# Wider value products in the first self attention, and gates carried across partitions by TensorE, in a four-layer transformer on eight cores

## The chip, the cores and the metric

The kernel runs as one launch on the 8 cores of one Trainium2 chip. The metric is the device time in microseconds of the slowest core: the median of three runs, 1077.08 us for the kernel before (1076.63 to 1122.62). In the traces a span runs from a core's first instruction to its last.

## The reference

Two sequences of 1024 tokens of 256 features go through four transformer layers, with 16 heads of 16 features. A condition vector gives each modulated normalisation its shift and scale, and each gated branch a gate: one number for each feature, the same for all tokens. A context of 154 rows is attended across.

```
x = x + gate_sa * self_attention(mod_ln(x))          # layer 0: all 1024 keys, softmax
x = x + cross_attention(ln(x), context)              #   154 keys
x = x + gate_ff * mlp_gelu(mod_ln(x))
x = x + g_msa * window_attention(mod_ln(x))          # layer 1: windows of 128 tokens
x = x + g_mca * topk_cross_attention(mod_ln(x))      #   best 16 of 154 keys
x = x + g_mlp * mlp_swiglu(mod_ln(x))
x = x + cross_attention(ada_ln(x), ada_ln(context))  # layer 2
x = x + gate_a * self_attention(mod_ln(x))           # layer 3, as layer 0 with other forms
x = x + cross_attention(ln(x), ln(context))
x = x + gate_m * mlp_gelu_tanh(mod_ln(x))
```

## The kernel before

Four cores share a sequence without exchanging anything. The program alternates eight token stages (normalise, project, multiply by weights, split into bf16 parts) with seven attentions. Up to the cross attention of layer 2 each core computes all 1024 tokens of its sequence; from the self attention of layer 3 on it takes only its own 256 queries.

Each engine has its own instruction stream, and the order of each stream is written out by hand: for TensorE (PE) `pe_token` and `pe_attention`, for ScalarE `act_token` and `act_attention`, for VectorE `dve_*`, for GpSimd `pool_*`, and for SyncE, which issues most DMAs, `sp_token`, `sp_attention` and `load_branches`. Streams meet only at semaphores, so an instruction that waits holds back all behind it on its engine. The items of a token stage come from a planner, `TokenOrder`, which lists them in the order in which all engines walk them; each product into one of four PSUM banks gets a number there (`lin`), and `lin_full` and `lin_free` count those.

**First self attention.** It goes through 8 halves, each of 512 queries and 4 heads (4 units of heads, 2 blocks of queries). A half first needs the row maxima of its scores, from 32 max tiles of 128 queries by 512 keys: PE writes them into a ring of two PSUM banks (L1300), VectorE reduces each (L1857), and a tile waits until the tile two before it is reduced. The maxima are split into bf16 parts (L1878, L1881), turned by PE (L1320), copied by ScalarE (L1703) and put by a small DMA (for this attention from ScalarE's queue, L1708, on other attentions from SyncE's, L1127) among the query rows, so that the exponent products come out with the maximum taken off. Then 16 steps `e` follow: two exponent products of 512 columns (L1335), the exponential on ScalarE (L1721) into a ring of four `probs` buffers, and value products (L1377), which multiply the probabilities of 128 keys with values and a column of ones. A step's max tiles belong to the next halves: one stands ahead of the step's value products and one behind them. Seven halves carry such tiles (the seventh 24 of them), the eighth none. `turn_raw` (L1549), `turn_norm` (L1557) and `turn_max` (L1320) stand at steps 3, 6 and 12; VectorE normalises the half before (L1830, L1832) behind `turn_raw`.

A value product goes into 32 of the 128 partitions, one strip for each head. Two steps give the probabilities of one tile of 128 keys for 4 heads. In each odd step four products take the first 256 queries of a key tile, in the step after it four take the other 256; for the first key tile four products of 512 stand at step 4 instead. The next half's step 0 and step 1 hold the last of them.

**Gates.** A modulation is computed with its features along the partitions (`mod`, one column for each 128 features); a gate is needed as a row repeated on every partition (`branch_gate`). `store_gates` (L1148) writes the columns to DRAM as 4-byte elements, 14 DMAs of 128 elements in all: 4 as attention 0 begins, 6 at its fifth half, 4 in attention 1. `load_branches` waits for them (L1159) and loads them as broadcast rows, with the branch's bias. GpSimd then multiplies weights and bias by the gate. All these issues stand in SyncE's queue, ahead of the next loads of queries (L1031) and weights (L496).

**The rest of the context values.** Of the 154 context rows, 128 fill one tile; the values of the other 26 are multiplied by PE into partitions 0 to 31 (L2077), copied out by ScalarE (L2123), and for layers 0, 2 and 3 brought by 12 DMAs (L1995) into four strips of 32 partitions, as `v_ctx_rest`. SyncE waits for these ahead of the loads of the later layers' modulation weights (L1209), on whose arrival GpSimd runs a long pass (L1224). This happens beside the max tiles of the first half.

Of the kernel before, what the change touches and what calls it, by code (L numbers as in the profile page):

```python
# [26 lines left out]
P = 128  # L27
B, N, D, H, HD = 2, 1024, 256, 16, 16
S, SP = 154, 160
SR = S - P  # L30
# [144 lines left out]

class TokenOrder:
# [5 lines left out]
    def __init__(self):  # L182
# [4 lines left out]
        for s, st in enumerate(TOKEN_STAGES):  # L187
# [19 lines left out]
            for t in range(len(phases) + CH - 1):  # L207
                for c in range(CH):
# [57 lines left out]
                    items.append(it)  # L266
            self.stages.append(items)
# [3 lines left out]
def build_program(nc, ins, out):  # L271
# [3 lines left out]
    with ctx:  # L275
# [13 lines left out]
        gate_rows = nc.dram_tensor("gate_rows", (MT, P), F32, kind="Internal").ap()  # L289
# [43 lines left out]
        def bf(ap):  # L333
# [69 lines left out]
        v_rest = weights[1][0:32, KV_WORDS:KV_WORDS + len(KV) * D].rearrange("p (l h e) -> p l h e", l=len(KV), e=HD)  # L403
# [19 lines left out]
        kc_full, vc_full, vc_ready, rest_placed = (sem(n) for n in ("kc_full", "vc_full", "vc_ready", "rest_placed"))  # L423
# [11 lines left out]
        gates_stored, branch_loaded, bias_gated, weights_gated, x_biased = (  # L435
            sem(n) for n in ("gates_stored", "branch_loaded", "bias_gated", "weights_gated", "x_biased"))
# [180 lines left out]
        def late_split(s):  # L617

            last = order.stages[s][-1]
            return last if last["kind"] == "q" and last["t0"] else None  # L620
# [49 lines left out]
        def pe_token(pe, s, attention_tail):  # L670
# [21 lines left out]
            for n_item, it in enumerate(order.stages[s]):  # L692
# [11 lines left out]
                if kind in ("proj", "down"):  # L704
# [7 lines left out]
                    for t in range(nt):  # L712
# [54 lines left out]
        def act_token(act, s):  # L767
# [336 lines left out]
        def sp_attention(sp, s):  # L1104
# [36 lines left out]
        GATES = [b[3] for s in range(STAGES) for b in branches(s) if b[3]]  # L1141

        def store_gates(sp, layer):

            for which, tile in GATES:
                if which == layer:
                    for at in range(MOD0[which] + tile, MOD0[which] + tile + KT):
                        sp.dma_start(gate_rows[at:at + 1, :].rearrange("k p -> p k"), mod[:, at:at + 1]).then_inc(gates_stored, 16)  # L1148
                        gates_issued[0] += 1

        gates_issued = [0]
        branch_rows = [0]
        for s in range(STAGES):
            branch_rows.append(branch_rows[-1] + sum(2 if gate else 1 for _, _, _, gate in branches(s)))

        def load_branches(sp, s):
            if s > 1:
                sp.wait_ge(x_biased, biased_tiles(s - 1))
            sp.wait_ge(gates_stored, 16 * gates_issued[0])  # L1159
            for i, _, bname, gate in branches(s):  # L1160
# [27 lines left out]

        def pool_gating(pool, s, piece):

            pool.wait_ge(branch_loaded, 16 * branch_rows[s + 1])
            if piece[0] == "bias":
# [75 lines left out]
        def pe_attention(pe, s, beside=None):  # L1268
# [1036 lines left out]
```

## Time and profile before

| | |
|---|---|
| median of three runs, lowest, highest | 1077.08, 1076.63, 1122.62 us |
| profiled execution, its own time | 1078.45 us |
| its span on the slowest core, core 7 | 1076.6 us |
| spans of cores 0 to 7 | 1069.9, 1058.0, 1060.1, 1074.0, 1073.6, 1062.1, 1062.3, 1076.6 us |
| core 7 busy: PE, VectorE, ScalarE, GpSimd | 906.3, 651.1, 528.2, 258.0 us |
| value products (L1377), 960 | 80.5 us busy, 409 ns each |
| max tiles (L1300), 320 | 132.2 us busy, 418 ns each |
| reduces of max tiles (L1857), 320 | 212.6 us busy, 690 ns each |
| mean DMA rate; packets, of them under 512 B | 65 GB/s; 46663, 13930 |

Durations and waits are read from the profiled execution, which is 1.37 us longer than the median. Where a line names several engines: PE is TensorE's products, PEld its weight loads, DVE is VectorE, ACT ScalarE, POOL GpSimd, SP SyncE, and SPq or ACTq the DMA-issuing queue of an engine. `x8` counts weight loads and products together in the chain of waits.

### The profile page before, as it was taken

To read this page: it belongs to the slowest core of one execution; us is meant where nothing else is said; L and a number is where in the kernel's file an instruction comes from. 1 tells how busy PE (TensorE), PEld (TensorE's weight loads), DVE (VectorE), ACT (ScalarE), POOL (GpSimd) and SP (SyncE) were. 2 spreads that over 40 slices of the span, in tenths; PEclk is the share of its full clock that TensorE was granted. 3 is DMA by queue.
4 is the path that set the end of the run, shared out by engine and by line. 5 is a ranking of instruction groups with operands and counts; after the bars stand their busy time and mean duration, and the time that the engine had idled before them with its cause. 6 is when DMAs were issued, how large, how long until landed. Compare 5 with 4: busy or idle time off the path is not lost.

```text
span 1076.6 us, 16568 instructions; the slowest of 8 cores (1058.0 to 1076.6 us)
## 1 busy us (share of the span) xinstructions
PE 906.3 (84%) x5536; PEld 450.6 (42%) x5536; DVE 651.1 (60%) x1916; ACT 528.2 (49%) x926; POOL 258.0 (24%) x324
## 2 busy tenths in 40 slices
PE   3989699999975789997786888879998788899577
PEld 1632233333241245665553444445646234434235
DVE  5988488888074442145558999975123665684231
ACT  2525366666732453234547878872111365347232
POOL 4511900800010042021215434643000121210020
PEclk9878899999996899997896565558999699889658
DMA  8574204000033700028203530000000420550110
GB/s 247 159 158 129 35 16 85 16 2 1 2 89 53 185 25 1 1 75 223 70 10 113 168 98 8 2 1 1 1 0 15 137 61 14 160 159 2 41 38 10
DMA packets 46663, 70.17 MB, mean 65 GB/s; under 512 B 13930, under 2 KB 35058, under 8 KB 45810
## 3 DMA queue, kind: packets, MB, share of 16 engines
q1 hardware_dynamic: 45958, 68.96, 24.0%
q8 instruction: 45, 0.74, 0.3%
q14 instruction: 40, 0.33, 0.1%
q10 hardware_dynamic: 620, 0.15, 0.1%
HBM read 52.46 MB, written 14.62 MB: 62 GB/s over the span
## 4 chain that ended last, share of the span: by engine, by line
PE 58%; DVE 18%; issue 9%; DMA 5%; ACT 5%; SPq 3%; POOL 1%; ACTq 0%; DVEq 0%; POOLq 0%
PE ps L738 9%; PE ps L720 9%; PE ps L1300 8%; PE ps L1377 6%; PE ps L750 6%; PE ps L1335 5%; DVE work L1860 3%; PE ps L1416 3%; DMA work<-work 2%; DVE work L1857 2%; DVE work L1935 2%; DVE work L1941 2%; ACT work L1721 2%; PE ps L759 2%; PE ps L1305 2%
## 5 line engine op out<-in xcount | busy, mean ns | idle before, releaser
L1721 ACT ACTIVATE work<-ps 128x1024 f32<-128x1024 f32 (+1 forms) x232 | 222.2, 984 | 171.9 <-PE ps L1377 59.4
L1857 DVE TENSOR_REDUCE work<-ps 128x1 f32<-128x512 f32 x320 | 212.6, 690 | 45.3 <-PE ps L1300 43.3
L1300 PE MATMUL ps<-work 96*128 96x512 bf16 x320 | 132.2, 418 | 9.8 <-DVE work L1857 8.1
L644 POOL TENSOR_TENSOR work<-work,minus_half 128x2 f32<-128x2 f32 (+1 forms) x36 | 26.1, 728 | 403.7 <-DVE work L856 403.7
L1860 DVE TENSOR_REDUCE work<-ps 128x2 f32<-128x308 f32 x144 | 62.5, 475 | 63.6 <-PE ps L1305 61.3
L738 PE MATMUL ps<-work,weights 128*128 128x512 f32 (+1 forms) x224 | 95.1, 587 | 2.7 <-ACT work L779 2.7
L1335 PE MATMUL ps<-work 98*128 98x512 bf16 x256 | 79.2, 391 | 10.3 <-DMA work<-work 8.8
L882 DVE TENSOR_TENSOR x<-x,ps 128x512 f32<-128x512 f32 (+1 forms) x34 | 21.7, 639 | 98.6 <-PE ps L720 98.2
L1377 PE MATMUL ps<-work,v_ones 128*32 128x256 f32 (+1 forms) x960 | 80.5, 409 | 0.6 <-ACT work L1721 0.6
L750 PE MATMUL ps<-work,weights 128*128 128x512 f32 (+1 forms) x144 | 67.9, 625 | 9.7 <-ACT work L779 7.3
L1300 PEld LDWEIGHTS ps<-work 96*128 96x128 bf16 x320 | 31.0, 98 | 104.2 <-DVE work L1857 77.9
L1266 POOL TENSOR_TENSOR work<-work 128x308 f32<-128x308 f32 x64 | 53.5, 836 | 79.3 <-ACT work L1774 72.0
L1830 DVE RECIPROCAL work<-ps 128x16 f32<-128x16 f32 (+1 forms) x48 | 11.7, 244 | 99.2 <-PE ps L1549 99.2
L720 PE MATMUL ps<-weights,work 128*128 128x256 f32 x288 | 65.6, 390 | 2.5 <-ACTq L813 1.4
L738 PEld LDWEIGHTS ps<-work,weights 128*128 128x128 f32 x224 | 44.6, 200 | 50.8 <-issue 48.7
L635 POOL TENSOR_TENSOR work<-work 128x512 bf16<-128x512 f32 (+1 forms) x36 | 45.6, 1268 | 77.3 <-DVE work L844 77.3
L1683 ACT ACTIVATE o_t<-ps,small 64x256 f32<-64x256 f32 (+1 forms) x96 | 43.4, 452 | 37.1 <-PE ps L1557 36.1
L720 PEld LDWEIGHTS ps<-weights,work 128*128 128x128 f32 x288 | 55.7, 195 | 12.8 <-ACTq L813 2.8
L1305 PE MATMUL ps<-work 96*128 96x154 bf16 (+1 forms) x288 | 44.8, 269 | 19.0 <-DVE work L1860 5.6
L779 ACT ACTIVATE work<-ps,mod 128x512 f32<-128x512 f32 (+1 forms) x30 | 21.4, 765 | 76.2 <-PE ps L684 76.2
L1765 ACT ACTIVATE work<-ps,work 128x154 f32<-128x154 f32 x128 | 42.8, 386 | 20.7 <-DVE work L1941 20.4
L1597 PE MATMUL ps<-work 96*128 96x154 bf16 x128 | 25.7, 301 | 32.0 <-ACT work L1765 31.8
(136 smaller groups left out, 1577.3 us busy)
## 6 DMA issues: line engine op xcount, KB each, us to landing
q_parts<-work SPq DMA_DIRECT2D x20, 384.0 KB, 2.8
work<-q_parts SPq DMA_DIRECT2D x37, 192.0 KB, 3.4
work<-q_parts SPq DMA_DIRECT2D x37, 128.0 KB, 3.3
k_parts<-work SPq DMA_DIRECT2D x12, 384.0 KB, 2.5
work<-k_parts SPq DMA_DIRECT2D x24, 192.0 KB, 3.5
work<-k_parts SPq DMA_DIRECT2D x24, 128.0 KB, 3.5
work<-q_parts SPq DMA_DIRECT2D x37, 64.0 KB, 3.2
weights<-in_L_xcond_w_ada SPq DMA_DIRECT2D x1, 2304.0 KB, 10.6
```

The costliest lines, as they stand in the source:

```text
L635: nc.gpsimd.tensor_tensor(third, rest, second, ALU.subtract).then_inc(lo_ready, 1)
L720: last = nc.tensor.matmul(ps[:, n % 4, at * D:(at + 1) * D], src, w[:, k, :], start=(k == 0), stop=(k == ks - 1))
L738: last = nc.tensor.matmul(ps[:, n % 4, 0:W], w[:, k, mm * P:(mm + 1) * P], xt[it["xt"] % 2][:, k, 0:W], start=(k == 0), stop=(k == KT - 1))
L750: last = nc.tensor.matmul(ps[:, n % 4, 0:wq], w[:, k, col:col + P], xt[it["xt"] % 2][:, k, 0:wq], start=(k == 0), stop=(k == KT - 1))
L1266: nc.gpsimd.tensor_tensor(tk_prob(k % 2), tk_exp(k % 2), tk_rest[k % 2], ALU.subtract).then_inc(prob_ready, 1)
L1300: last = nc.tensor.matmul(dst, qs[0:R_PAIRS, j, t * P:(t + 1) * P], k_cols(a, u, R_PAIRS, j, kh * CW, CW), start=True, stop=True)
L1305: last = nc.tensor.matmul(dst[:, b * S:(b + 1) * S], qs[0:R_MAX, j, t * P:(t + 1) * P], k_cols(a, u, R_MAX, j, 0, S), start=True, stop=True)
L1335: last = nc.tensor.matmul(dst, k_cols(a, u, R_ALL, j, kt * P, P), qs[0:R_ALL, j, :], start=True, stop=True)
L1377: last = nc.tensor.matmul(out_bank[32 * j:32 * j + 32, cols], v_ones[:, kt, u * HG + j, :], pr[:, j % 2 * CW + cols.start:j % 2 * CW + col ...
L1721: nc.scalar.activation(dst, src, ACT.Exp, scale=SCALE).then_inc(exp_done, 1)
L1857: ins_ = nc.vector.tensor_reduce(rows_max[:, j, t, kh:kh + 1], src, AX.X, ALU.max)
L1860: ins_ = nc.vector.tensor_reduce(negs[:, jp * 2:jp * 2 + 2, t], src[:, 0:2 * S].rearrange("p (a s) -> p a s", a=2), AX.X, ALU.max, negate= ...
```

## The change

Three parts, with the rest of the program as it was.

1. In the first self attention the value products take 512 queries at once, four of them at each odd step from 3 on (key tiles 0 to 6), and those of key tile 7 at step 1 of the next half; even steps have none. A key tile's `pv_done` comes one step earlier.
2. The gates don't go through DRAM: `gate_across` multiplies the gate's column, broadcast as stationary matrix, with the identity, two fp32 products of 128 by 128 for each gate, which puts the gate as a row on all partitions of a PSUM bank. ScalarE copies it to `branch_gate`. The first gate is made beside the max tiles of the first half, behind the context pieces; the others are new items at the ends of token stages 1, 2, 3 (two of them), 5 and 6. `store_gates`, its waits and the loads of `branch_gate` are gone from SyncE; in attention 1 `load_branches` is issued two halves earlier.
3. The rest of the context values for layers 0, 2 and 3 is multiplied straight into the four strips of partitions (8 products of 64 columns for 2 of 256, 4 copies by ScalarE for 1); the 12 DMAs and their waits are gone.

```diff
+def branch_gates(s):
+    st = TOKEN_STAGES[s]
+    slots = [(0, st["proj"][2] if st["proj"] else None), (1, st["mlp"][5] if st["mlp"] else None)]
+    return [(slot, gate) for slot, gate in slots if gate]
...
+            gates = branch_gates(s + 1) if 0 < s < len(TOKEN_STAGES) - 1 else []
+            if gates:
+                items.append(dict(kind="gates", spec=("gates",), t0=0, nt=0, w=0, lin=n["lin"], gates=gates))
+                n["lin"] += len(gates)
...
+                if kind == "gates":
+                    for i, (_, gate) in enumerate(it["gates"]):
+                        n = it["lin"] + i
+                        lin_wait(pe, n)
+                        pe.wait_ge(mod_ready, MODULATED[gate[0]])
+                        gate_across(n % 4, gate).then_inc(lin_full, 1)
...
+                if kind == "gates":
+                    act.wait_ge(weights_gated, gated_count[s + 1])
+                    act.wait_ge(bias_gated, bias_count[s + 1])
+                    for i, (slot, _) in enumerate(it["gates"]):
+                        n = it["lin"] + i
+                        act.wait_ge(lin_full, n + 1)
+                        nc.scalar.activation(branch_gate[:, slot, :], ps[:, n % 4, 0:D], ACT.Copy).then_inc(lin_free[n % 4], 1)
...
-            branches_after = {1: 4}.get(s, 2 if late_split(s) else 0)
+            branches_after = 2 if late_split(s) else 0
             if s == 1:
                 sp.wait_ge(mod_ready, len(EARLY_ADA) + len(LATE_ADA))
-                store_gates(sp, "L3")
-            if s == 0:
-                store_gates(sp, "L0")
...
                     load_late_ada(sp, 4)
-                    store_gates(sp, "L1")
...
-            sp.wait_ge(gates_stored, 16 * gates_issued[0])
...
-                if gate:
-                    at = MOD0[gate[0]] + gate[1]
-                    row = gate_rows[at:at + KT, :].rearrange("k p -> (k p)").unsqueeze(0)
-                    sp.dma_start(branch_gate[:, i, :], row.to_broadcast([P, D])).then_inc(branch_loaded, 16)
...
+        def gate_across(bank, gate):
+            which, tile = gate
+            for k in range(KT):
+                at = MOD0[which] + tile + k
+                last = nc.tensor.matmul(ps[:, bank, k * P:(k + 1) * P], mod[:, at:at + 1].to_broadcast([P, P]), ident[:, :], start=True, stop=True)
+            return last
...
-                    kt, late = (e // 2, 0) if e % 2 else (e // 2 - 1, 1)
-                    if not late:
-                        pv_wait(p, e)
-                    cols = slice(late * CW // 2, (late + 1) * CW // 2)
+                    if e % 2 or e == 0:
+                        return
+                    kt = e // 2 - 1
+                    pv_wait(p, e - 1)
                     if kt == 0:
-                        if not late:
-                            return
                         pv_first(p)
-                        cols = slice(0, CW)
                     for j in range(HG):
                         pr = probs[(p * E + 2 * kt + j // 2) % NPR]
-                        last = nc.tensor.matmul(out_bank[32 * j:32 * j + 32, cols], v_ones[:, kt, u * HG + j, :],
-                                                pr[:, j % 2 * CW + cols.start:j % 2 * CW + cols.stop], start=(kt == 0), stop=(late == 1 and kt == NT - 1))
-                    if late:
-                        last.then_inc(pv_done, 2)
+                        last = nc.tensor.matmul(out_bank[32 * j:32 * j + 32, :], v_ones[:, kt, u * HG + j, :],
+                                                pr[:, j % 2 * CW:(j % 2 + 1) * CW], start=(kt == 0), stop=(kt == NT - 1))
+                    last.then_inc(pv_done, 2)
...
             def values_due(p, e):
-                if wide(a):
-                    at = e - lag
-                    if at >= 1:
-                        pv_step(p, at)
-                    elif p:
-                        pv_step(p - 1, E + at)
-                elif e >= lag:
-                    pv_step(p, e - lag)
+                if e:
+                    pv_step(p, e - 1)
                 elif p:
-                    pv_step(p - 1, E + e - lag)
+                    pv_step(p - 1, E - 1)
+                if wide(a) and e == 1 and p:
+                    pv_step(p - 1, E)
...
             if s == 0:
                 pe.wait_ge(kc_hi_ready, KC_TILES)
                 pe.wait_ge(vc_ready, 2 * len(KV))
+                pe.wait_ge(first_gate_ready, 1)
...
-            for l in REST_LAYERS:
-                for j in range(HG):
-                    sp.dma_start(v_ctx_rest[32 * j:32 * j + SR, l, :, j, 0:HD],
-                                 v_rest[0:SR, l, :, :].rearrange("p (u j) e -> p u j e", j=HG)[:, :, j, :]).then_inc(rest_placed, 16)
...
+                if i == 4 * len(KV):
+                    (_, gate), = branch_gates(1)
+                    pe.wait_ge(vc_ready, 2 * (len(KV) - 1))
+                    gate_across(2, gate).then_inc(first_gate_full, 1)
...
+                    for k in range(KT):
+                        of_head = w[:, k, D:2 * D].rearrange("p (u j e) -> p u j e", j=HG, e=HD)
+                        for j in range(HG):
+                            last = nc.tensor.matmul(ps[32 * j:32 * j + 32, 2 + l % 2, D:D + UNITS * HD], ctx_t[:, KV_CTX[l], k, at:at + rows],
+                                                    of_head[:, :, j, :], start=(k == 0), stop=(k == KT - 1))
...
+                for j in range(HG):
+                    rows = slice(32 * j, 32 * j + SR)
+                    last = nc.scalar.activation(v_ctx_rest[rows, l, :, j, 0:HD],
+                                                ps[rows, 2 + l % 2, D:D + UNITS * HD].rearrange("p (u e) -> p u e", e=HD), ACT.Copy)
+                last.then_inc(vc_ready, 1)
+            act.wait_ge(first_gate_full, 1)
+            nc.scalar.activation(branch_gate[:, 0, :], ps[:, 2, 0:D], ACT.Copy).then_inc(first_gate_ready, 1)
```

## Rows read from the trace of the kernel before

**Rows 1.** The page: its span, and one group of DMAs (count, KB, us to landing).
```profile
span 1076.6 us, 16568 instructions; the slowest of 8 cores (1058.0 to 1076.6 us)
...
q_parts<-work SPq DMA_DIRECT2D x20, 384.0 KB, 2.8
```

**Rows 2.** The cores' spans: one of the other long ones.
```profile
core 3: 1074.0 us, clock 0.854
```

**Rows 3.** PE's waits, 79 to 120 us (total, times, longest): core 7, then core 3.
```profile
PE ps L1335 <- DMA work<-work: 8.8, 1, 8.8
...
PE ps L1320 <- DVE work L1881: 4.8, 1, 4.8
PE ps L1335 <- DMA work<-work: 2.6, 2, 2.2
```

**Rows 4.** PE's waits, 306 to 362 us: cores 7, 3, 5.
```profile
PE ps L1349 <- DMA work<-work: 16.8, 1, 16.8
...
PE ps L1349 <- DMA work<-work: 15.1, 2, 10.5
...
PE ps L1349 <- DMA work<-work: 10.2, 2, 7.7
```

**Rows 5.** Waits of SyncE's DMA queue over the span, core 7.
```profile
SPq L1159 <- DMA gate_rows<-mod: 19.2, 1, 19.2
```

**Rows 6.** SyncE's timeline (start, us, line, tiles): core 7 three times, then core 6.
```profile
80.84 11.16 SPq L1995 DMA_DIRECT2D v_ctx_rest<-weights  x12
...
94.24 3.08 SPq L1148 DMA_DIRECT2D gate_rows<-mod  x4
...
339.46 1.76 SPq L1148 DMA_DIRECT2D gate_rows<-mod  x4
...
328.15 1.76 SPq L1148 DMA_DIRECT2D gate_rows<-mod  x4
```

**Rows 7.** Chain of waits (start, us, what), core 7: around the two stalls.
```profile
103.96 12.67 DMA work<-work
...
116.67 1.03 PE ps L1335 x2
...
328.58 10.74 DMA q_parts<-work
```

**Rows 8.** Chain of waits, core 7: steps 3 and 4, and a steady step, of one half.
```profile
149.50 0.70 DVE work L1857
...
150.34 0.38 PE ps L1300
150.72 0.44 PE ps L1549 x4
...
151.81 0.99 PE ps L1377 x8
...
163.25 0.57 PE ps L1377 x8
...
164.14 0.43 PE ps L1335 x2
164.58 0.22 PE ps L1300
```

**Rows 9.** DMA view, 105 to 117 us in 40 slices, core 7.
```profile
GB/s 59 23 0 0 0 0 0 0 0 0 0 0 0 0 0 0 0 0 0 0 0 0 0 0 0 0 0 0 0 0 0 0 0 0 0 0 0 0 0 0
```

**Rows 10.** GpSimd's timeline, core 3, in the first self attention (in brackets: idle before).
```profile
102.53 5.58 POOL L1224 TENSOR_TENSOR weights<-weights,work 128x2560 f32<-128x2560 f32 x1 [38.33 <-DMA weights<-in_L_xcond_w_ada]
```

**Rows 11.** ScalarE's timeline, core 7: one pair of exponentials in the eighth half.
```profile
291.87 1.94 ACT L1721 ACTIVATE work<-ps 128x1024 f32<-128x1024 f32 x2 [0.44 <-PE ps L1377]
```

**Rows 12.** Chain of waits, core 7: start of the top-k attention.
```profile
570.24 0.28 PE ps L1597 x4
```

**Rows 13.** ScalarE's timeline, core 7: copy of context values of a layer.
```profile
52.19 0.39 ACT L2121 ACTIVATE v_ctx<-ps 128x256 f32<-128x256 f32 x1 [1.60 <-PE ps L2077]
```

**Rows 14.** Windows, core 7: A:B, length, busy PE, PEld, DVE, ACT, POOL, PEclk, DMA share, GB/s.
```profile
70.00:76.00 6.00, 4.26 (x8) 0.72 (x7) 5.61 (x11) 0.00 (x0) 0.00 (x0) 0.50 0.94 218
```

More of the change, by code:

```diff
@@ L434, in build_program @@
         parts_stored = sems("parts_stored", SPLITS)
-        gates_stored, branch_loaded, bias_gated, weights_gated, x_biased = (
-            sem(n) for n in ("gates_stored", "branch_loaded", "bias_gated", "weights_gated", "x_biased"))
+        branch_loaded, bias_gated, weights_gated, x_biased = (
+            sem(n) for n in ("branch_loaded", "bias_gated", "weights_gated", "x_biased"))
+        first_gate_full, first_gate_ready = sem("first_gate_full"), sem("first_gate_ready")
         x_final, out_stored = sem("x_final"), sem("out_stored")
@@ L617, in late_split @@
         def late_split(s):
-            last = order.stages[s][-1]
+            last = [it for it in order.stages[s] if it["kind"] != "gates"][-1]
             return last if last["kind"] == "q" and last["t0"] else None
@@ L1139, in branches @@
             return found + ([(1, *st["mlp"][3:])] if st["mlp"] else [])
[L1141 to L1151, printed above, removed]
         branch_rows = [0]
         for s in range(STAGES):
-            branch_rows.append(branch_rows[-1] + sum(2 if gate else 1 for _, _, _, gate in branches(s)))
+            branch_rows.append(branch_rows[-1] + len(branches(s)))
         def load_branches(sp, s):
@@ L1158, in load_branches @@
                 sp.wait_ge(x_biased, biased_tiles(s - 1))
-            sp.wait_ge(gates_stored, 16 * gates_issued[0])
-            for i, _, bname, gate in branches(s):
+            for i, _, bname, _ in branches(s):
                 sp.dma_start(branch_bias[:, i, :], ins["branch_bias"][BRANCH_BIASES.index(bname):][0:1, :].to_broadcast([P, D]))\
                     .then_inc(branch_loaded, 16)
-                if gate:
-                    at = MOD0[gate[0]] + gate[1]
-                    row = gate_rows[at:at + KT, :].rearrange("k p -> (k p)").unsqueeze(0)
-                    sp.dma_start(branch_gate[:, i, :], row.to_broadcast([P, D])).then_inc(branch_loaded, 16)
         def biased_tiles(s):
@@ L1187, in ln_uses @@
             return max(it["ln"] + 1 for st in order.stages[:s + 1] for it in st if "ln" in it)
+        MODULATED = {"L0": len(EARLY_ADA), "L1": len(EARLY_ADA) + 2, "L3": len(EARLY_ADA) + len(LATE_ADA)}
+        def gate_across(bank, gate):
[4 more added lines that the diff above has]
+            return last
         def pool_gating(pool, s, piece):
             pool.wait_ge(branch_loaded, 16 * branch_rows[s + 1])
+            if piece[0] != "x" and s == 1:
+                pool.wait_ge(first_gate_ready, 1)
+            if piece[0] != "x" and s > 1:
+                it = order.stages[s - 1][-1]
+                for n in range(it["lin"], it["lin"] + len(it["gates"])):
+                    pool.wait_ge(lin_free[n % 4], n // 4 + 1)
             if piece[0] == "bias":
@@ L1459, in pe_attention @@
                         turn_max(p + 1)
-            for e in ((E - 2, E - 1, E) if lag == 2 else (E - 1,)):
-                pv_step(HV - 1, e)
+            pv_step(HV - 1, E if wide(a) else E - 1)
             return last_outputs(pe, s)
@@ L2075, in context_piece @@
                     pe.wait_ge(vc_ready, 2 * (l - 1))
-                for k in range(KT):
-                    last = nc.tensor.matmul(ps[0:rows, 2 + l % 2, t * D:(t + 1) * D], ctx_t[:, KV_CTX[l], k, at:at + rows],
-                                            w[:, k, D:2 * D], start=(k == 0), stop=(k == KT - 1))
+                if t == 0 or l not in REST_LAYERS:
+                    for k in range(KT):
+                        last = nc.tensor.matmul(ps[0:rows, 2 + l % 2, t * D:(t + 1) * D], ctx_t[:, KV_CTX[l], k, at:at + rows],
+                                                w[:, k, D:2 * D], start=(k == 0), stop=(k == KT - 1))
+                else:
+                    for k in range(KT):
+                        of_head = w[:, k, D:2 * D].rearrange("p (u j e) -> p u j e", j=HG, e=HD)
+                        for j in range(HG):
+                            last = nc.tensor.matmul(ps[32 * j:32 * j + 32, 2 + l % 2, D:D + UNITS * HD], ctx_t[:, KV_CTX[l], k, at:at + rows],
+                                                    of_head[:, :, j, :], start=(k == 0), stop=(k == KT - 1))
                 if t == len(CTX_TILES) - 1:
@@ L2121, in _ @@
                 nc.scalar.activation(v_ctx[:, l, :, 0:HD], ps[:, 2 + l % 2, 0:D].rearrange("p (h e) -> p h e", e=HD), ACT.Copy).then_inc(vc_ready, 1)
-                rest = ps[0:32, 2 + l % 2, D:2 * D].rearrange("p (h e) -> p h e", e=HD)
-                nc.scalar.activation(v_rest[:, l, :, :] if l in REST_LAYERS else v_topk_rest[:, :, 0:HD], rest, ACT.Copy).then_inc(vc_ready, 1)
+                if l == 0:
+                    act.wait_ge(ones_ready, HG)
+                if l not in REST_LAYERS:
+                    rest = ps[0:32, 2 + l % 2, D:2 * D].rearrange("p (h e) -> p h e", e=HD)
+                    nc.scalar.activation(v_topk_rest[:, :, 0:HD], rest, ACT.Copy).then_inc(vc_ready, 1)
+                    continue
+                for j in range(HG):
[5 more added lines that the diff above has]
+            nc.scalar.activation(branch_gate[:, 0, :], ps[:, 2, 0:D], ACT.Copy).then_inc(first_gate_ready, 1)
             act_attention(act, 0)
```

7 lines of the change are left out of this document (1 added, 6 removed).

## Prediction

> **What bounds the kernel now.** I read the page first: the slowest of eight cores spans 1076.6 us, while the fastest is done after 1058.0 [rows 1]. The cores do the same work and exchange nothing, so that gap of 18.6 us is waiting. Next come the waits of TensorE by stretch. Between 79 and 120 us, inside the first self attention, core 7 waits 8.8 us for the DMA of row maxima; core 3 waits 2.6 us there and 4.8 us more for VectorE's split of the maxima [rows 2, 3]. Between 306 and 362 us, as cross attention 0 begins, core 7 waits 16.8 us in one piece, core 3 15.1 us in two, core 5 10.2 us in two of which the longer is 7.7 [rows 4].
>
> Then I looked for what those transfers stand behind. SyncE's queue shows one wait of 19.2 us for stores into gate_rows [rows 5]. Its timeline shows the twelve copies of context values at 80.84 us, the four gate stores of layer 0 at 94.24, and the four of layer 3 at 339.46 [rows 6]. The chain of waits runs 12.67 us through one small DMA that starts at 103.96, and TensorE's first pair of exponent products after it takes 1.03 us [rows 7], against 0.43 in a steady step [rows 8]. From 105.3 us on the DMA engines move nothing that shows as a rate [rows 9]. So it isn't bandwidth: some fifty packets of 4 bytes are still on the way, and the row maxima wait among them. In the second place a q_parts store lands only after 10.74 us [rows 7], where the kernel's usual one takes 2.8 [rows 1]. It starts before this core's own gate stores (339.46), but 0.43 us after the same stores of core 6 at 328.15 [rows 6].
>
> Between these stalls attention 0 is bound by TensorE: a steady step is an exponent pair of 0.43, a first max tile of 0.22, value products of 0.57 and, up to the next pair at 164.14, a second max tile of 0.32: 1.54 us, with no idle time [rows 8].
>
> **The change, part by part.**
>
> *Stores of gates and of context values go.* SyncE no longer issues twelve copies (11.16 us) and fourteen gate stores (the four at 94.24 took 3.08 us of issuing, and the 19.2 us wait behind them) [rows 5, 6]. Everything queued behind moves up: the loads of later modulation weights by some 12 us, and so GpSimd's long pass over them, which on core 3 takes 5.58 us from 102.53 [rows 10], just as VectorE splits the maxima there. I take it that the pass held VectorE, and that the 4.8 us wait goes with it. Core 7 then: 1076.6 - 8.8 - 1.2 (the cold pair's 0.6 [rows 7, 8], and as much again for the rest of its step, an estimate) - (16.8 - 2.5) = 1052.3. The 2.5 that stays at the cross attention is the shorter of core 5's two pieces (10.2 - 7.7) [rows 4]. Core 3: 1074.0 - 4.8 - 2.6 - (15.1 - 2.5) = 1054.0 [rows 2 to 4]. I take 1053 for the longest of the eight. Bounds: all of the 2.5 goes too (-2.5); or GpSimd's pass, moved to where the max tiles of the first half are reduced, holds VectorE there for as long as it held core 3 (+4.8); what is late next in the cross attention is the load of query parts, behind the same queue.
>
> *Value products of 512.* An old pair of steps is 2 x 1.54 = 3.08. In the new pair one step has value products of 512 columns: 0.43 + 0.22 + 0.99 + 0.32 = 1.96, as the step from 151.16 (150.72 + 0.44) shows today [rows 8]. The other has none, and that too occurs today, ahead of 150.72: without the 0.57 us of cover the second max tile waits until VectorE has reduced the tile two before it. That reduce starts at 149.50, when the tile before is out, takes 0.70, and the waiting tile ends at 150.34 + 0.38 = 150.72, so this step takes 1.22 us and not 0.43 + 0.22 + 0.22 = 0.87 [rows 8]. The new pair is 1.96 + 1.22 = 3.18, +0.10. VectorE is what TensorE now waits for, in every second step. Seven such pairs a half, and one further stall of 0.35 (1.22 - 0.87) where VectorE normalises the half before: 7 x 0.10 + 0.35 = +1.05 a half; six halves 6.3, and the seventh, with 24 of 32 max tiles, 0.8: +7.1. The eighth has no max tiles, and ScalarE's exponentials there come in pairs of 1.94 us with 0.44 idle behind value products [rows 11]; with products issued a step earlier this idle goes: 8 x 0.44 = -3.5. Net +3.6. Bounds: two more such stalls in each half from VectorE's other work, 7 x 0.70 = 4.9, so +8.5 net; or the seven halves as today and the eighth half's gain alone, -3.5.
>
> *Gates by TensorE.* Each is four instructions of 128 columns in fp32; four turning instructions of that width take 0.44 [rows 8]. Only those at the end of the third layer's query stage stand on the path: there the top-k's score products follow the previous products at 570.24 at once [rows 12]. Two gates: +0.88 (from 2 x 0.28, the four 154-column products of that row, up to 2 x 0.99). The copies from PSUM are on ScalarE behind them; the later multiplications wait only in GpSimd. The other gates (stages 1, 2, 5, 6) end a stage in which TensorE next waits for query parts: costed at nothing, or 0.44 each if that cover is gone. The first gate falls among context pieces: 0.44 beside cold max tiles that VectorE reduces, at nothing. TensorE's next work waits for its copy only after the whole first half of max tiles, so it isn't late.
>
> *Context values.* The rest products of a layer keep their 512 columns in all but are sixteen instructions instead of four. An added one costs (2 x 0.57 - 0.99) / 4 = 0.04 [rows 8], so twelve cost +0.45 a layer at most; as much less where the four strips overlap. I take +0.07: +0.2 over three layers. ScalarE's three more copies of about 0.39 fit into the 1.60 idle ahead of its copy [rows 13].
>
> **Sum.** 1053 + 3.6 + 0.9 + 0.2 = 1057.7 of span. The profiled execution is 1078.45 around a span of 1076.6, 1.85 more, so 1059.6 by that measure; the median of the runs shown, 1077.08, lies 1.37 below the profiled one: 1058.
>
> **Rivals.**
> *TensorE stays the bound* (0.13). If VectorE's reduces were not late, the plain step would be 0.87 and the pair 1.96 + 0.87 = 2.83, -0.25; seven halves of seven pairs give -12.2 and the eighth -3.5, so 1058 - 3.6 - 15.7 = 1039, or 1046 where half of that shows. For it: four reduces of 0.70 are 2.80 a pair, just under 2.83. Against it: the late reduce of 149.50 is there in today's only such step, and only two banks hold the tiles [rows 8]. The Trainium skill, "TensorEngine Tiling (Array Packing)", Key Properties, says that changing the tiling mode drains TensorE; the products of 32 columns of weights leave and enter such a mode half as often now. By that rule the trace's gap between two products of 256 and one of 512 is expected and TensorE gains; by today's row of a step without products VectorE takes it back. The first would end near 1039 to 1046, the second at 1058.
>
> *The stalls are not the 4-byte stores* (0.17). The late q_parts store of 10.74 us starts before this core's gates [rows 7], and weight loads of the next stage share the queue. If the longer piece stays as on core 5 (7.7 us) or the whole as on core 7 (16.8 against 2.5), the time is 1058 + 7.7 to 14.3 = 1066 to 1072 [rows 4]. Against it: rate zero in the first stall [rows 9], and core 6's stores at just the time of the second.
>
> *TensorE's clock falls in attention 0* (0.06), slower. Around 70 to 76 us, where VectorE bounds the work and TensorE is busy 4.26 of 6 us, the granted clock is 0.50, the 1.2 GHz level [rows 14]. The new pattern leaves TensorE idle 0.35 us in each pair. If that drops the clock in a half, its steps take up to 1.54 longer each: 16 x 1.54 = 24.6 us a half. One half makes 1083, no change; two make 1107, slower by over 2%, and all seven 1230. Against it: right after today's step of 1.22, with the same wait, 512 columns of products take 0.99 and not twice that [rows 8]. The Trainium skill, "TensorE: Matmul & The Clock Gate", HAM oscillation, warns that small pauses between groups of matmuls can make this clock swing; no run here shows it at so short pauses.
>
> **Numbers.** Forecast 0.64 (its own range 1048 to 1067), TensorE as bound 0.13, stalls that stay 0.17, clock 0.06. The likeliest gives 1058. The range 1043 to 1072 leaves out the clock rival, half of the first rival and the forecast's tails. Within 2%, about what a measurement of this kernel tells from no change, is 1055.5 to 1098.6. Of the forecast 0.38 lies below that, since its centre is only 2.5 above the bound: 0.64 x 0.38 + 0.13 = 0.37 faster; 0.64 x 0.62 + 0.17 = 0.57 the same; 0.06 slower.
>
> **What would show it.** After: value products of 512 only, about 1.0 us each, and steps without them with an idle time of about 0.35 behind VectorE's reduce; a half longer by about 1 us and the eighth shorter by 3.5; no wait above 3 us at the row-maxima DMA in attention 0 and none above 5 in cross attention 0; cores within some 8 us of each other. Wrong would be: steps of 0.87 (first rival), a q_parts store that still lands after 10 us (second), a granted clock below 1 in the first attention (third), or VectorE stopped beside GpSimd's pass at about 92 us.

## The result and the profile after

The changed kernel takes 1053.61 us (median of 4 runs, 1050.84 to 1053.70) where the kernel before takes 1076.97 beside it: a ratio of 0.9778, 95% interval 0.9758 to 0.9798. Forecast were 1058 and a range of 1043 to 1072. It is faster by 2.2%, which is just past the bound to which the forecast gave 0.37; the likeliest single case of the three was no measurable change. On later chips some runs had cores with a lowered granted clock; the ratios below leave such runs out, and lengths of halves come from stretches that none of it touched.

The page of the changed kernel, slowest core: its span, the chain by engine, and two groups (busy us, mean ns, idle before).

```profile
span 1051.5 us, 15803 instructions; the slowest of 8 cores (1039.8 to 1051.5 us)
...
PE 55%; DVE 24%; issue 9%; ACT 6%; DMA 3%; SPq 1%; POOL 1%; ACTq 0%; DVEq 0%; POOLq 0%
...
L1867 DVE TENSOR_REDUCE work<-ps 128x1 f32<-128x512 f32 x320 | 206.3, 687 | 47.7 <-PE ps L1319 45.6
...
L1393 PE MATMUL ps<-work,v_ones 128*32 128x512 f32 x512 | 69.1, 612 | 0.4 <-ACT work L1731 0.4
```

The cores now lie within 11.7 us of each other where it was 18.6 [rows 1] and some 8 were forecast. VectorE's share of the chain went from 18% to 24%. The value products became 512 instructions of 69.1 us in place of 960 of 80.5: 11 us less of TensorE's busy time, of which little arrives.

What became of the two waits, in TensorE's waits of core 7 (total, times, longest), 290 to 365 us:

```profile
PE ps L1324 <- DMA work<-q_parts: 1.1, 1, 1.1
...
PE ps L1368 <- DMA work<-work: 0.3, 1, 0.3
```

The second line answers to the 16.8 us of [rows 4]; the longest such wait of any core is now 2.5 us, on core 3. The wait for row maxima in the first attention [rows 3] is absent from all eight cores up to 125 us.

The steady steps, in the chain of waits of core 7 (start, us, what):

```profile
146.68 0.43 PE ps L1354 x2
147.11 0.22 PE ps L1319
147.33 1.00 PE ps L1393 x8
148.32 0.34 PE ps L1319
148.66 0.02 issue
148.68 0.70 DVE work L1867
149.39 0.05 issue
149.43 0.39 PE ps L1319
149.82 0.43 PE ps L1354 x2
```

This is the forecast pair: a step of 1.98 with products, then a step of 1.16 without, in which the second max tile waits for VectorE's reduce of the tile two before it (its exponent products and first max tile run beside that reduce, so the chain doesn't name them); together 149.82 - 146.68 = 3.14, forecast 3.18, before 3.08.

The eighth half, by ScalarE's copy of a half's output (first and second line: core 7 before; third and fourth: core 6 after).

```profile
276.10 0.60 ACT L1672 ACTIVATE work<-ps 128x512 f32<-128x512 f32 x1 [0.38 <-PE ps L1377]
...
295.00 0.60 ACT L1672 ACTIVATE work<-ps 128x512 f32<-128x512 f32 x1 [1.19 <-PE ps L1377]
```
```profile
272.48 0.60 ACT L1682 ACTIVATE work<-ps 128x512 f32<-128x512 f32 x1
...
289.52 0.60 ACT L1682 ACTIVATE work<-ps 128x512 f32<-128x512 f32 x1 [1.19 <-PE ps L1393]
```

18.90 became 17.04. Taken from the same copies, the second to the eighth half of every kernel measured, from the output of one half to that of the next (range over the cores):

| kernel | steady half (2nd, 3rd, 5th, 6th), us | 4th half | 7th | 8th |
|---|---|---|---|---|
| before | 25.7 (2nd up to 26.6) | 25.8 to 32.5 | 23.8 | 18.9 |
| changed | 26.5 | 27.3 to 29.9 | 24.6 | 17.0 |
| changed, measured again | 26.5 | 26.8 to 30.5 | 24.6 | 17.0 |
| gates and rest only (first run, second run) | 25.7 | 25.8 to 30.1, 26.4 to 30.7 | 23.8 | 18.9 |
| products only | 26.5 (2nd up to 29.0) | 26.5 to 31.3 | 24.6 | 17.0 |
| stores without their wait | 26.5 | 26.5 to 31.5 | 24.6 | 17.0 |
| twelve copies back | 26.5 (2nd up to 30.2) | 27.3 to 31.6 | 24.6 | 17.0 |
| two heads in each step | 31.4 | 31.4 to 31.8 | 29.0 | 22.1 |
| half reduces | 24.3 | 25.7 to 30.1 | 22.9 | 17.0 |
| wide in the eighth half only (two runs) | 25.7 | 25.7 to 30.8, 25.9 to 30.7 | 23.8 | 17.0 |
| the same, GpSimd's passes cut | 25.7 (2nd up to 26.7) | 25.7 to 26.7 | 23.8 | 17.0 |

### The profile page after: what moved, and what is told of

Its sections match the earlier page's. It is cut to its first block, busy times and chain, and to the rows that moved or that the text cites. A ratio compares the mean times of both kernels' runs of the same rounds, so it can differ in the third digit from the quotient of the medians.

```text
span 1051.5 us, 15803 instructions; the slowest of 8 cores (1039.8 to 1051.5 us)
## 1 busy us (share of the span) xinstructions
PE 895.5 (85%) x5152; PEld 442.8 (42%) x5152; DVE 649.8 (62%) x1916; ACT 535.7 (51%) x942; POOL 258.2 (25%) x324
## 4 chain that ended last, share of the span: by engine, by line
PE 55%; DVE 24%; issue 9%; ACT 6%; DMA 3%; SPq 1%; POOL 1%; ACTq 0%; DVEq 0%; POOLq 0%
PE ps L754 9%; PE ps L730 8%; PE ps L1319 7%; PE ps L1393 6%; DVE work L1867 6%; PE ps L766 4%; PE ps L1431 4%; DVE work L1870 4%; PE ps L1354 3%; PE ps L1324 2%; DVE work L1945 2%; DVE work L1951 2%; ACT work L1731 2%; PE ps L1402 1%; PE ps L1567 1%
## 5 line engine op out<-in xcount | busy, mean ns | idle before, releaser
L1731 ACT ACTIVATE work<-ps 128x1024 f32<-128x1024 f32 (+1 forms) x232 | 226.2, 983 | 147.5 <-PE ps L1354 59.1
L1867 DVE TENSOR_REDUCE work<-ps 128x1 f32<-128x512 f32 x320 | 206.3, 687 | 47.7 <-PE ps L1319 45.6
L754 PE MATMUL ps<-work,weights 128*128 128x512 f32 (+1 forms) x224 | 91.9, 571 | 2.7 <-ACT work L795 2.7
L766 PE MATMUL ps<-work,weights 128*128 128x512 f32 (+1 forms) x144 | 66.3, 613 | 9.6 <-ACT work L795 7.3
L1840 DVE RECIPROCAL work<-ps 128x16 f32<-128x16 f32 (+1 forms) x48 | 11.7, 244 | 96.8 <-PE ps L1559 96.6
L1393 PE MATMUL ps<-work,v_ones 128*32 128x512 f32 x512 | 69.1, 612 | 0.4 <-ACT work L1731 0.4
```

Of the source, the lines that this page charges most:

```text
L754: last = nc.tensor.matmul(ps[:, n % 4, 0:W], w[:, k, mm * P:(mm + 1) * P], xt[it["xt"] % 2][:, k, 0:W], start=(k == 0), stop=(k == KT - 1))
L766: last = nc.tensor.matmul(ps[:, n % 4, 0:wq], w[:, k, col:col + P], xt[it["xt"] % 2][:, k, 0:wq], start=(k == 0), stop=(k == KT - 1))
L1393: last = nc.tensor.matmul(out_bank[32 * j:32 * j + 32, :], v_ones[:, kt, u * HG + j, :], pr[:, j % 2 * CW:(j % 2 + 1) * CW], start=(kt == ...
L1731: nc.scalar.activation(dst, src, ACT.Exp, scale=SCALE).then_inc(exp_done, 1)
L1867: ins_ = nc.vector.tensor_reduce(rows_max[:, j, t, kh:kh + 1], src, AX.X, ALU.max)
```

## The experiments

**The parts alone.** First, gates and rest by TensorE with the old products, and the old transfers with the new products.

```diff
-                    if e % 2 or e == 0:
-                        return
-                    kt = e // 2 - 1
+                    kt, late = (e // 2, 0) if e % 2 else (e // 2 - 1, 1)
...
```

> The changed kernel with the old value products of 256 in every step: gates and rest by TensorE alone. My theory: the gain is the transfers that went, and the wide products cost some 3.5 us net (a steady half 26.5 us in the changed kernel, 25.7 before, times six, and the eighth half shorter by 1.9). So 1053.6 - 3.5 = about 1050, a steady half of 25.7 with steps of 1.54. Rival, TensorE gains from wide products (pair 2.83): this kernel lies at 1060 or above.

> The kernel before with only the value products of 512 at each second step. My theory: 1077 + 3.5 = about 1080, both long waits (for the row maxima in the first attention, some 9 us on core 7; in the first cross attention some 10 to 17) still there, steady half 26.5 us. Rival, wide products gain: 1062 or below.

Products alone: ratio 1.0013, interval 0.9942 to 1.0085, no gain; the waits are still there (core 7, TensorE's waits from 290 to 370 us):

```profile
PE ps L1349 <- DMA work<-work: 15.8, 1, 15.8
```

Gates and rest alone: 0.9867 (0.9734 to 0.9999). They were measured again beside the changed kernel itself.

> Gates and rest by TensorE, value products of 256 throughout, beside the changed kernel on one chip. My theory: 3.5 us below it (halves of 25.7 for 26.5, and an eighth longer by 1.9). Rival: level with it or above.

> The changed kernel as it stands, beside the next two on one chip. It should give its ratio of 0.978 to the kernel before again, some 1050 to 1054.

Gates and rest: 0.9776 (0.9716 to 0.9835); the changed kernel there 0.9821 (0.9745 to 0.9898), which has the expected 0.978 in it. The intervals overlap, and the lowest times, 1052.50 and 1052.42 us, are level, so the expected 3.5 us is neither seen nor excluded in whole times. The halves tell the two apart (table): with old products, steady ones of 25.7 for 26.5 and an eighth of 18.9 for 17.0, as expected. That wide products gain 15 us is refuted: alone they gain nothing, and gates and rest without them reach 0.9776. So the 2.2% is the transfers'.

**The stores without their wait.** The fourteen 4-byte stores back at their places; nothing loads them or waits for them.

```diff
             if s == 1:
                 sp.wait_ge(mod_ready, len(EARLY_ADA) + len(LATE_ADA))
+                store_gates(sp, "L3")
+            if s == 0:
+                store_gates(sp, "L0")
...
                     load_late_ada(sp, 4)
+                    store_gates(sp, "L1")
```

> The changed kernel with the fourteen 4-byte gate stores issued where they stood before, but nobody loads them or waits for them. Theory A, the packets themselves hold up the transfers behind them on the DMA engines: waits for the row maxima of 3 to 11 us in the first attention and of 8 to 16 in the first cross attention come back on most cores, 1065 to 1077. Theory B, the harm came from SyncE's wait for the stores ahead of its next loads: no such waits, 1053 to 1056 (only the issuing, 1.8 and 3.1 us of SyncE).

Ratio 1.0014 (0.9958 to 1.0069): all the gain is gone. On core 2, in TensorE's waits from 290 to 370 us and in SyncE's timeline and the chain of waits:

```profile
PE ps L1383 <- DMA work<-work: 17.6, 1, 17.6
```
```profile
337.22 1.76 SPq L1173 DMA_DIRECT2D gate_rows<-mod  x4
```
```profile
327.01 10.07 DMA q_parts<-work
```

The wait in the cross attention is back on all cores, 9.9 to 17.6 us, by theory A. So it isn't SyncE's wait but the stores themselves. Theory A also said the first attention's wait for row maxima would come back; it did not (1.1 us at most). Without the twelve copies the stores are issued at 84.78 on that core, some 10 us earlier than in the kernel before. On cores 2, 4 and 6 another wait stands there instead, on core 2 from 79 to 125 us:

```profile
PE ps L1354 <- DVE work L1906: 5.1, 1, 5.1
```

The load behind the stores lands late, GpSimd's pass over it runs from 102.23 to 107.80, and VectorE's split of the maxima ends only then (the hold is taken up in the next experiment). The row maxima go out at 108.72, and by the trace's landings the last of the stores has landed at 108.2. On the other cores too the last lands before they go out, or at most 2.8 us behind.

As before, a store of q_parts takes 10 us though it starts ahead of this core's own gate stores. In the kernel before, the late q_parts stores (7.6 to 10.7 us, on cores 0, 3, 4 and 7) start 0.4 to 6.8 us after the gate stores of the other core of a pair (1, 2, 5 and 6), and here those of cores 2, 4 and 6 (6.9 to 10.1 us) start 2.4 to 10.4 after the gate stores of 3, 5 and 7. That a neighbour's stores hold up a core's transfers is a reading of these pairs. It takes for granted, as the prediction did with core 6, that all cores start together: each core's times count from its own first instruction, and the traces don't give the offsets. No run tried it by itself.

**The twelve copies alone.** Gates and products changed, the context's rest as before.

```diff
+            for l in REST_LAYERS:
+                for j in range(HG):
+                    sp.dma_start(v_ctx_rest[32 * j:32 * j + SR, l, :, j, 0:HD],
+                                 v_rest[0:SR, l, :, :].rearrange("p (u j) e -> p u j e", j=HG)[:, :, j, :]).then_inc(rest_placed, 16)
...
+            sp.wait_ge(rest_placed, 16 * HG * len(REST_LAYERS))
```

> The changed kernel with the old way of the context's rest values (twelve copies by SyncE), so that gates and wide products are all that is changed. Theory A, the 4-byte gate stores alone made both waits: no wait for row maxima above 3 us in the first attention and none above 5 in the first cross attention; 1050 to 1056, and where GpSimd's first long pass falls on VectorE's split at about 103 us, as on cores 3 and 6 of the kernel before, some 5 us more on such a core. Theory B, the twelve copies hold up the row maxima too: waits of 3 us or more there on several cores, 1058 to 1065.

Its times, 1067.83 us at the lowest, give no usable ratio, so neither range of the expectation is tested by them. The trace tells: no wait for row maxima above 0.3 us in the first attention, 2.3 at most in the cross attention. So theory B is refuted, and theory A holds for the cross attention.

In the first attention neither the stores alone nor the copies alone bring the long wait back; it appears only where both are there, in the kernel before and with the products alone (up to 7.2 us). In the kernel before, the wait goes with how far the stores reach past the row maxima: where the last store lands 12.4 to 14.7 us after they go out (cores 0, 2, 4 and 7), TensorE waits 5.6 to 11.0 us, and where it lands 0.7 to 8.1 us after (cores 1, 3, 5 and 6), at most 2.6. So the copies seem to matter here by making the stores late; no run had the stores late without the copies.

On cores 1, 3, 5 and 7 TensorE waits some 5 us for the split of the maxima instead. On core 5, in TensorE's waits from 79 to 130 us and then in the timelines of VectorE and GpSimd:

```profile
PE ps L1340 <- DVE work L1892: 4.5, 1, 4.5
```
```profile
102.07 4.44 DVE L1889 CAST work<-work 128x16 bf16<-128x16 f32 x1
```
```profile
100.91 5.57 POOL L1244 TENSOR_TENSOR weights<-weights,work 128x2560 f32<-128x2560 f32 x1 [38.22 <-DMA weights<-in_L_xcond_w_ada]
```

A cast of 16 columns, which takes 0.17 us where nothing stands by, ends at 106.51; GpSimd's multiplication ends at 106.48. So the twelve copies cost through the load behind them: it comes so late that GpSimd's pass meets the split. On cores 2, 4 and 6 a later pass meets the next split, and the second half is 28.1 to 30.2 us. Without the copies the pass starts at 94.40 on core 7 of the changed kernel and misses most of it.

**VectorE's reduce halved.** The maxima of the first attention over half the keys.

```diff
-                    ins_ = nc.vector.tensor_reduce(rows_max[:, j, t, kh:kh + 1], src, AX.X, ALU.max)
+                    ins_ = nc.vector.tensor_reduce(rows_max[:, j, t, kh:kh + 1], src[:, 0:CW // 2] if wide(a) else src, AX.X, ALU.max)
```

> The changed kernel where VectorE takes the maximum over half the keys of each max tile in the first attention, so that a reduce takes about 0.37 us for 0.70 (the other half of the maximum is left out). Theory, VectorE's late reduce is what the empty step costs: the empty step falls from 1.2 to about 0.87, the pair from 3.15 to 2.84, a steady half from 26.5 to about 24, and attention 0 gets 15 us shorter, the time 1030 to 1040. Rival, TensorE itself is slower around the wide products: the pair stays above 3.1 and the time at 1048 or above.

The chain of waits, core 3:

```profile
149.71 0.99 PE ps L1393 x8
150.70 0.32 PE ps L1319
151.02 0.43 PE ps L1354 x2
151.46 0.48 PE ps L1319 x2
151.93 0.43 PE ps L1354 x2
152.37 0.22 PE ps L1319
152.58 1.00 PE ps L1393 x8
```

A pair of 2.87, without one piece of VectorE in it, and a half of 24.3 for 26.5. So VectorE's late reduce is what the wide products cost; left to itself TensorE would have gained 0.21 a pair. The expected 1030 to 1040 was not seen: the lowest time is 1051.4, with a granted clock of 0.84 to 0.85 on six of the eight cores, and the fourth half stayed at up to 30.1.

**Two heads in each step.** If the empty step is the trouble, spread the 512-column products: two heads as soon as their probabilities are there, every step.

```diff
-                    for j in range(HG):
-                        pr = probs[(p * E + 2 * kt + j // 2) % NPR]
+                    pr = probs[(p * E + e) % NPR]
+                    for b in range(2):
+                        j = e % 2 * 2 + b
                         last = nc.tensor.matmul(out_bank[32 * j:32 * j + 32, :], v_ones[:, kt, u * HG + j, :],
...
```

> The changed kernel with value products of 512 queries in each step, for the two heads whose probabilities the step two before has made, not for four heads in each second step. Theory, VectorE's late reduce in the empty step is what the wide products cost: here no step but one a half is empty, two products of 512 take 0.50 to 0.57, the step 1.47 to 1.54, a steady half 24.7 to 25.7, so 1053.6 - 6 to 12 = 1042 to 1048. Rival, the products' entering and leaving the 32-column form is what costs, once a step: step 1.54 or more and 1050, as with products of 256.

Both times were wrong: ratio 1.0249 (1.016 to 1.0338), and a steady half of 31.4. The chain of waits, core 0:

```profile
173.27 0.43 PE ps L1354 x2
173.71 0.22 PE ps L1319
173.92 0.98 PE ps L1392 x4
174.90 0.32 PE ps L1319
```

Two products of 512 columns take 0.98 us (`x4` counts their weight loads too), as four do. Products into different strips of 32 partitions run side by side, so halving their number saves nothing, and the step came to 1.95. I had read 0.57 and 0.99 as times that grow with the number of products; they grow with the columns, and two strips cost as much as four. Of the rival, a cost of entering and leaving the form, 0.15 us a step is possible (2 x 0.57 - 0.99); what that part is was not tried. The Trainium skill, "TensorEngine Tiling (Array Packing)", Key Properties, says that different tiles can execute in parallel; this trace agrees, four products in 0.99 us and two in 0.98.

**Wide products where they pay.** Old products for the seven halves with max tiles, new for the eighth.

```diff
-                if kind == "self" and wide(a):
+                if kind == "self" and wide(a) and p == HV - 1:
...
+                    if p == HV - 1 and e >= 3:
+                        pv_step(p, e - 1)
```

> The changed kernel with value products of 256 in each step for the seven halves that carry max tiles, and of 512 in each second step only for the eighth half, which carries none. My theory: steps of 1.54 and halves of 25.7 as before, and the eighth half shorter by 1.9: some 5 us below the changed kernel, 1048 to 1050, and 1.5 to 2 below the kernel with products of 256 throughout. Rival, the halves don't add up on the slowest core, since what follows waits for transfers: within 1 us of the changed kernel.

0.9765 (0.9706 to 0.9825), the lowest times 1048.97 and 1049.45; halves of 25.7 and an eighth of 17.0 as expected. The changed kernel's lowest on the same chip is 1052.42, some 3.5 us more; the intervals overlap, so the whole times don't separate the two.

**GpSimd's passes cut.** One thing was left in all of these, the long fourth half. In the changed kernel, core 6, GpSimd's and VectorE's timelines:

```profile
181.20 3.42 POOL L1243 TENSOR_TENSOR weights<-weights,work 128x1536 f32<-128x1536 f32 x1
```
```profile
182.69 1.97 DVE L1888 CAST work<-work 128x16 bf16<-128x16 f32 x1
```

The cast ends at 184.66 and the pass at 184.62, the same picture as above, now with the last layer's modulation weights.

```diff
-                link(nc.gpsimd.tensor_tensor(part, part, cond_silu.unsqueeze(1).to_broadcast([P, m1 - m0, D]), ALU.mult))
+                pieces = [part[:, at:at + 2, :] for at in range(0, m1 - m0, 2)]
+                for piece in pieces:
+                    link(nc.gpsimd.tensor_tensor(piece, piece, cond_silu.unsqueeze(1).to_broadcast([P, 2, D]), ALU.mult))
```

> The kernel with wide products in the eighth half alone, and GpSimd's passes over the late modulation weights cut into pieces of at most 128x512 (the long ones were 128x2560 and 128x1536, 5.6 and 3.4 us). Theory, a short VectorE operation of the split of the maxima is held until GpSimd's running operation ends, by up to the length of that: now at most some 1.2 us, so the fourth half, which is 25.7 to 30.7 us in the traces so far, comes to 25.7 to 27 on all cores, and the slowest core gains 2 to 4 us on the uncut kernel. Rival, the fourth half is held by something else (the loads of modulation weights landing there): it still reaches 29 to 31 on some cores, no gain.

> The kernel with wide products in the eighth half alone, uncut, beside the cut one on one chip: some 2.4% below the kernel before, the fourth half up to 30 us on some cores.

The fourth half is 25.7 to 26.7 on all cores, the longest such operation of VectorE 1.18 us, where the uncut kernel beside it has up to 30.7. So the holds became shorter with the operations that make them. The lowest times are 1045.88 and 1046.45, the uncut kernel's 1048.94; the ratios, 0.972 (0.9631 to 0.9809) and 0.979 (0.9687 to 0.9893), overlap. These are the lowest times of any kernel here, but only against the kernel before is the gain clear. The second half became up to 1 us longer, since the cut passes last longer and meet the next split: on core 4, where it is 26.7, a subtraction of the split runs from 128.19 to 129.37, and GpSimd's pieces end at 129.34.

## Why the prediction was right, and where not

*The stalls.* The waits went with the 4-byte stores, as forecast. In the cross attention the stores alone bring the wait back, so there the mechanism is shown; in the first attention it takes the copies as well, and that they only make the stores late is argued. The fifty packets of 4 bytes were a misreading. In the DMA view of core 7 of the kernel before, from 105.6 to 116.5 us:

```profile
DMA packets 0, 0.00 MB, mean 0 GB/s; under 512 B 0, under 2 KB 0, under 8 KB 0
```

No packet is recorded in these 11 us, and yet both SyncE's wait for the gate stores and the DMA of the row maxima end only at 116.5 to 116.6 us. What holds the two until then the trace doesn't show. The prices were too low. The cross attention, from its first to its last pair of exponent products, went on core 7 from 68.4 to 50.4 us, 18.0 less, where 14.3 was taken; the 2.5 us that were to stay became 0.3. On core 3 the 4.8 us hold was put down to GpSimd's pass rightly, but the view ended at 120 us: a second hold of the same sort made its fourth half 32.5 instead of 25.7, and that term stood nowhere in the sum. It is 29.5 after, 2.9 over the steady half.

*The longest core.* I took 1053 for the longest of eight from cores 7 and 3 alone. With the other 4.7 us the forecast was 1057.0 for core 7 and 1058.7 for core 3. They came to 1047.4 and 1051.5, and core 6, which stands in no term of the sum (1062.3 before), is now as long as core 3. This is the step that failed: two cores that were long in one execution stood for the longest of all, and what else made them long was left out.

Core 7 came out 9.6 below its forecast. The cross attention gave 3.7 of it (18.0 for 14.3). Another 3.1 lie where nothing was changed: from 714.7 to 847.0 us it ran 132.3 us at a granted clock of 0.89, the same stretch after is 129.2 us at 0.92, and core 0 of the kernel before took 128.6 at 0.92:

```profile
714.70:847.00 132.30, 122.15 (x448) 71.52 (x448) 47.84 (x130) 33.07 (x56) 16.25 (x21) 0.89 0.07 19
```
```profile
687.20:816.40 129.20, 118.91 (x447) 70.17 (x446) 47.73 (x131) 32.96 (x56) 16.25 (x21) 0.92 0.07 20
```
```profile
711.20:839.80 128.60, 118.46 (x448) 69.82 (x448) 47.66 (x130) 32.98 (x56) 16.25 (x21) 0.92 0.07 20
```

(Windows, core 7 before, core 7 after, core 0 before: length, busy time of TensorE, its weight loads, VectorE, ScalarE, GpSimd, clock, DMA share, GB/s.) Before, cores 4 to 7 all took 131.5 to 132.9 us there and cores 0 to 3 127.4 to 129.2; after, all eight take 127.4 to 129.4. So the slowest core of the kernel before carried 3 us that the change doesn't explain. From the end of the cross attention to the top-k core 7 is 4.5 us shorter (178.4 to 173.9) where 0.9 more was forecast. Over the cores this stretch is 172.9 to 178.4 before and 173.7 to 176.4 after, and on cores 1 to 3 it became 0.9 to 2.3 longer; so core 7 stood at the long end of a spread, and what of its 4.5 belongs to the change is open. The rest of core 7 is 2.6 longer than forecast; its fourth half alone is 3.2 above a steady one.

That the time came out only 4 us from the forecast is thus in part luck. The transfers alone can't be read by taking the products and gates off the 1051.5: gates and rest with the old products, measured by themselves, left the slowest core at 1050.4 to 1055.1 us in four executions, so that the 3.7 of the halves (below) doesn't show in whole times.

*The products.* Net +3.6 was forecast, from +1.05 a half, +0.8 for the seventh and -3.5 for the eighth. Measured +0.80, +0.76 and -1.86; with the first half taken like the next five, and the holds of the fourth left out, +3.7. The sum is right because two terms were mis-sized in opposite directions, which is luck. A pair costs 0.06 and not 0.10 (3.14 for 3.18), so seven make 0.42 of a half's 0.80, and the 0.38 that is left is near the 0.35 taken for VectorE's other work. In the eighth half I counted eight idle pieces of 0.44; ScalarE's timeline before has 2.6 us in five places (0.87 and four of 0.44), of which 0.8 stay after.

*Gates and context.* The two gates ahead of the top-k, +0.88 forecast, in the chain of waits of core 7:

```profile
541.66 0.89 PE ps L1199 x8
542.55 0.28 PE ps L1607 x4
```

0.89, on the path as foreseen. The rest by TensorE shows no cost: the first exponent products start at 80.1 to 82.8 us, before at 80.8 to 83.7.

*The rivals.* TensorE as the bound: refuted for this kernel, and the half reduces show what it would take. Stalls that stay: refuted; ahead of the cross attention the q_parts stores now land after 2.5 to 4.4 us on all cores. The clock: 1.00 from 143.96 to 170.50 on core 7, with the new idle time in it. What the prediction cites on small pauses stands in the Trainium skill, "TensorE: Matmul & The Clock Gate", under "A second HAM failure mode: psum-queue depth-cycling"; this stretch shows no such swing.

*The chances.* 0.57 stood for the same and the result was just on the other side, so the mode of the chances missed where the range held. The gap of 2.5 us between forecast and bound was smaller than the uncertainty of the longest core.

## What to carry to other kernels

Stores of 4-byte elements were paid for here by other transfers, whether anyone waited for the stores or not (ratio 1.0014 with them back and unwaited for), so look at what lands late rather than at who waits for the store itself. A wider product that leaves a step empty takes away the cover under which another engine kept up: sum the pair of steps, with the ring's waits, not the busy time. And end no list of waits at the first stall; on core 3 of the kernel before the same hold came a second time some 90 us later.

## What was not expected of the hardware

Small casts and subtractions of VectorE between tiles in SBUF are held until GpSimd's running operation ends (102.07 + 4.44 = 106.51 against 100.91 + 5.57 = 106.48; 184.66 against 184.62), while its reduces of PSUM run on beside the same passes: 2.54 us for four of them with and without. The Trainium skill, "SBUF — State Buffer", Who interferes with whom, says that casts in a two-port mode contend with GpSimd for one pair of ports and that the second to start blocks until the first is finished, whereas a reduce doesn't; both agree with these rows, though which mode the casts ran in no trace shows.

Four fp32 products of 512 columns into four strips take 0.99 us and two take 0.98.
